# Block attention in which each image is multiplied with its own keys alone, and a buffer fill cut into eighteen pieces

## What was changed

The two images of a block are kept apart: the first one's keys lie on partitions 0 to 35 and the second one's on 64 to 99. Each matmul of energies and of attention is split into one for each image, with half the columns. The values are computed in two halves of 64 output rows. The decay and the masked energies have 36 queries per head instead of 72, on 100 partitions. The gates' matmul takes all 112 rows, 96 of them zero. The fill of `slots` goes out in eighteen transfers, each behind a count of emptied projection banks, and so do the rows of padding of `out` (two) and expert 0's weights. The ranks of the first four batches go through the projection banks and are copied to SBUF by ScalarE. Constants and buffers follow the new layout.

```diff
+KEYS = 64 + SEQ
...
-    m, n = np.arange(BLK)[:, None], np.arange(BLK)[None, :]
-    keep = (n >= m) & (n // SEQ == m // SEQ)
-    c[:BLK, _C["diff"]] = (n - m) * keep
-    c[:BLK, _C["keep"]] = keep
+    m, n = np.arange(SEQ)[:, None], np.arange(SEQ)[None, :]
+    for at in (0, 64):
+        c[at:at + SEQ, _C["diff"]] = (n - m) * (n >= m)
...
-        hold1 = sb("hold1", [P, 2 * NTOK])
-        xnT = hold1[0:HALF, :].rearrange("p (f n) -> p f n", f=2)
+        hold1 = sb("hold1", [P, 2 * NTOK + 64 - SEQ])
+        xnT = hold1[0:HALF, 0:2 * NTOK].rearrange("p (f n) -> p f n", f=2)
...
-        decay = sb("decay", [BLK, HEADS, BLK])
-        ed = sb("ed", [BLK, 2, PAIRS, 2 * BLK])
-        vp = [sb(f"vp{w}", [BLK, 2 * PAIRS, 4 * HD]) for w in range(2)]
+        decay = sb("decay", [KEYS, PAIRS, 2, 2, SEQ])
+        ed = sb("ed", [KEYS, PAIRS, 4 * SEQ])
+        vp = [sb(f"vp{w}", [P, 2 * PAIRS, 4 * HD]) for w in range(2)]
+        ranked = sb("ranked", [P, 4 * E])
...
-        ps_p = bank[3]
-        ps_o = bank[4][0:HALF, 0:2 * BLK]
+        ps_s = bank[2]
+        ps_p = [trio[:, 0, :], trio[:, 1, :]]
...
+            if n in PLACE_AT:
+                values = (("r", PLACE_AT[n]),) + values
...
-            sp.dma_start(slots[0:FILLED, :].rearrange("(p f j) d -> p f (j d)", p=P, f=FILLS),
-                         zin[0][:, :, :].rearrange("p j d -> p (j d)").unsqueeze(1)
-                         .broadcast_to([P, FILLS, SJ * ROW])).then_inc(slots_clear, 16)
-            sp.dma_start(out[NTOK:NTOK + CAP, :].rearrange("(p j) d -> p j d", j=SJ),
-                         zin[0][0:SP_, :, 0:D]).then_inc(pads_out, 16)
+
+            empty_rows = slots[0:FILLED, :].rearrange("(p f j) d -> p f (j d)", p=P, f=FILLS)
+            for i in range(2 * FILLS):
+                sp.wait_ge(ring_taken, 2 + 5 * i // 3)
+                part = slice(i % 2 * P // 2, (i % 2 + 1) * P // 2)
+                sp.dma_start(empty_rows[part, i // 2, :],
+                             zin[0][part, :, :].rearrange("p j d -> p (j d)")).then_inc(slots_clear, 16)
+            for i in range(2):
+                sp.wait_ge(ring_taken, 2 + 5 * (2 * FILLS + i) // 3)
+                part = slice(i * SP_ // 2, (i + 1) * SP_ // 2)
+                sp.dma_start(out[NTOK:NTOK + CAP, :].rearrange("(p j) d -> p j d", j=SJ)[part],
+                             zin[0][part, :, 0:D]).then_inc(pads_out, 16)
+
+            def apart_in_time(e, i):
+
+                if isinstance(e, int) and e == 0:
+                    sp.wait_ge(ring_taken, 36 + 2 * i)
...
+            for w in range(2):
+                pool.memset(g1[w][0:HALF, :], 0.0).then_inc(pads_zero, 1)
+            pool.memset(wg2_s[0:HALF, :], 0.0).then_inc(pads_zero, 1)
+            pool.memset(hold1[0:HALF, 2 * NTOK:], 0.0).then_inc(pads_zero, 1)
...
-            pool.wait_ge(slots_clear, 16)
...
             def scatter(t):
+                pool.wait_ge(slots_clear, 16 * 2 * FILLS)
...
-                               item(("v", n))[0:BLK, 0:D].rearrange("p (j x d) -> p j x d", x=2, d=HD),
+                               item(("v", n))[:, 0:D].rearrange("p (j x d) -> p j x d", x=2, d=HD),
...
+            def ranks_out(i):
+                src = item(("r", i))
+                need(act, slot_ready, i)
+                act.activation(ranked[:, 0:E * (BATCH[i][1] - BATCH[i][0])], src[:, 0:E * (BATCH[i][1] - BATCH[i][0])],
+                               ACT.Copy).then_inc(ranked_ready, 1)
+                act.wait_ge(ranked_ready, i + 1)
+                act.sem_inc(ring_taken, 1)
...
-                dve.tensor_tensor(ed[:, :, :, :], trio[0:BLK, :, 0:4 * BLK].rearrange("p j (f n) -> p f j n", f=2),
-                                  decay_v, ALU.mult).then_inc(ed_ready, 1)
+                dve.tensor_tensor(ed[:, :, :], trio[0:KEYS, :, 0:4 * SEQ], decay_v, ALU.mult).then_inc(ed_ready, 1)
...
-                dve.scalar_tensor_tensor(gos[0:HALF, :, n * BLK:(n + 1) * BLK], gate[c % 2][:, :, i * BLK:(i + 1) * BLK], 1.0,
-                                         ps_o.rearrange("p (f n) -> p f n", f=2), ALU.add,
-                                         ALU.mult).then_inc(go_ready, 1)
+
+                for f in range(2):
+                    ins = dve.scalar_tensor_tensor(
+                        gos[0:HALF, f, n * BLK:(n + 1) * BLK].rearrange("p (x n) -> p x n", x=2),
+                        gate[c % 2][:, f, i * BLK:(i + 1) * BLK].rearrange("p (x n) -> p x n", x=2), 1.0,
+                        duo[0:HALF, :, f * SEQ:(f + 1) * SEQ], ALU.add, ALU.mult)
+                ins.then_inc(go_ready, 1)
...
-                pe.matmul(out_[0:HALF, 0:CHUNK], wg2_s[HALF:HALF + G, f * HALF:(f + 1) * HALF],
-                          g1[c % 2][HALF:HALF + G, :], start=True, stop=True).then_inc(ring_full, 1)
+                pe.wait_ge(pads_zero, 4)
+                pe.matmul(out_[0:HALF, 0:CHUNK], wg2_s[:, f * HALF:(f + 1) * HALF], g1[c % 2][:, :], start=True,
+                          stop=True).then_inc(ring_full, 1)
 
             def values(n):
+
                 out_ = item(("v", n))
                 for k in range(2):
-                    mm = pe.matmul(out_[0:BLK, 0:D], xnT[:, k, n * BLK:(n + 1) * BLK], wv_s[:, k, :], start=(k == 0),
-                                   stop=(k == 1))
+                    for x in range(2):
+                        at = n * BLK + x * SEQ + k * NTOK
+                        mm = pe.matmul(out_[64 * x:64 * x + 64, 0:D], hold1[0:HALF, at:at + 64], wv_s[:, k, :],
+                                       start=(k == 0), stop=(k == 1))
                 mm.then_inc(ring_full, 1)
 
-            items = {"q": query, "k": key, "g": gates, "v": values}
+            def ranks(i):
+                n = BATCH[i][1] - BATCH[i][0]
+                part = 0 if n == 4 else 1
+                out_ = item(("r", i)) if i < NB - 2 else ps_p[i - (NB - 2)]
+                pe.wait_ge(counts_ready, i + 1)
+                pe.wait_ge(half_ones, 2)
+                pe.matmul(out_[:, 0:E * n], tri_h[:, :], cnt[part][:, :, 1:n + 1], start=True, stop=False)
+                pe.matmul(out_[:, 0:E * n], ones_h[:, :], upto[part][:, :, 0:n], start=False,
+                          stop=True).then_inc(ring_full if i < NB - 2 else places_done, 1)
+
+            items = {"q": query, "k": key, "g": gates, "v": values, "r": ranks}
 
             def energy(n):
+
                 c, i = n // CB, n % CB
                 if i == 0:
                     pe.wait_ge(ring_taken, ORDER[("q", c, 1)] + 1)
                 need(pe, ed_ready, n)
-                cols = slice(i * BLK, (i + 1) * BLK)
                 for f in range(2):
                     for j in range(PAIRS):
                         rows_ = slice(32 * j, 32 * j + 32)
-                        mm = pe.matmul(trio[0:BLK, j, f * 2 * BLK:(f + 1) * 2 * BLK], kT[c % 2][f][rows_, cols],
-                                       qm[c % 2][f][rows_, :, cols], start=True, stop=True)
+                        for x in range(2):
+                            at = i * BLK + x * SEQ
+                            keys = SEQ if x else 64
+                            mm = pe.matmul(trio[64 * x:64 * x + keys, j, f * 2 * SEQ:(f + 1) * 2 * SEQ],
+                                           kT[c % 2][f][rows_, at:at + keys],
+                                           qm[c % 2][f][rows_, :, at:at + SEQ], start=True, stop=True)
                 mm.then_inc(energy_done, 1)
 
             def attention(n):
+
                 pe.wait_ge(ring_taken, ORDER[("v", n)] + 1)
                 pe.wait_ge(ed_ready, n + 1)
                 need(pe, go_ready, n)
                 for f in range(2):
                     for odd in range(2):
                         for j in range(PAIRS):
-                            mm = pe.matmul(ps_o[32 * j:32 * j + 32, f * BLK:(f + 1) * BLK],
-                                           vp[n % 2][:, PAIRS * f + j, 2 * HD * odd:2 * HD * (odd + 1)],
-                                           ed[:, f, j, odd * BLK:(odd + 1) * BLK], start=(odd == 0),
-                                           stop=(odd == 1))
+                            for x in range(2):
+                                rows_ = slice(64 * x, 64 * x + SEQ)
+                                mm = pe.matmul(duo[32 * j:32 * j + 32, x, f * SEQ:(f + 1) * SEQ],
+                                               vp[n % 2][rows_, PAIRS * f + j, 2 * HD * odd:2 * HD * (odd + 1)],
+                                               ed[rows_, j, (2 * f + odd) * SEQ:(2 * f + odd + 1) * SEQ],
+                                               start=(odd == 0), stop=(odd == 1))
                 mm.then_inc(av_done, 1)
...
```

More of the change, by code:

```diff
@@ L78 @@
 _at = 0
-for _name, _n in (("ident", P), ("mask", 2), ("tri", P), ("diff", BLK), ("keep", BLK), ("iota", E), ("ids", NT),
+for _name, _n in (("ident", P), ("mask", 2), ("tri", P), ("diff", SEQ), ("keep", SEQ), ("iota", E), ("ids", NT),
```

(83 more changed lines are left out.)

## The program it belongs to

```python
h = patches(x) @ W.T + b                                   # (64, 36, 192)
a = layernorm(h)
q, k, v = (silu(a @ w) for w in (Wq, Wk, Wv))              # 12 heads of 16
energy = einsum("bhnd,bhmd->bhnm", q, k) * decay           # decay[n, m] = exp(log_slope * (n - m)), 0 for n < m
out = einsum("bhnm,bhmd->bhnd", energy, v)
out = layernorm((out * sigmoid(a @ Wg1 @ Wg2)) @ Wo, ln_w, ln_b)
h = h + out
z = layernorm(h)
top_i, w = top2(softmax(z @ gate_w.T))                     # at most cap = 720 tokens for an expert
buf = zeros(8 * cap, 192).at[slot of (token, choice)].set(z)
y = buf + (silu(g) * u) @ w2       with g, u = rmsnorm(2 * buf) * norm_w @ w13
h = h + weighted sum of each token's two rows of y
```

## The kernel as it stood

| | |
|---|---|
| Median of 3 runs | 384.05 us |
| The profiled execution | 383.64 us, its span 381.8 us |
| Mean granted TensorE clock in it | 0.975 |
| PE (TensorE matmuls) busy | 351.5 us, 92% of the span |
| DVE (VectorE) busy | 201.6 us, 53% |
| ACT (ScalarE) busy | 179.5 us, 47% |
| POOL (GpSimd) busy | 148.0 us, 39% |
| From 140 to 160 us: PE, DVE, ACT busy | 20.00, 12.78, 12.17 of 20 us |
| From 140 to 160 us: granted clock, DMA share | 1.00, 0.14 |

### One profiled run, no edit

How to read it: one execution, slowest core, us unless ns; L and a number is a source line. 1 busy time by engine, 2 the same in 40 slices (tenths; PEclk the granted TensorE clock), 3 DMA queues, 4 the chain that set the end, 5 groups by cost and what they waited for, 6 DMA issues and landing times.

```text
span 381.8 us, 9816 instructions
## 1 busy us (share of the span) xinstructions
PE 351.5 (92%) x3486; PEld 300.7 (79%) x3489; DVE 201.6 (53%) x644; ACT 179.5 (47%) x460; POOL 148.0 (39%) x144
## 2 busy tenths in 40 slices
PE   4899999999999999994699999999999999999960
PEld 4799967767766676672259999999999999999950
DVE  0455656265585657678836545463555544453210
ACT  0151062445556656635454655555555646544220
POOL 3001075010174272377700361808163452708441
PEclk9999999999999999998699999999999999999995
DMA  6955796000010110111177473745645464604221
GB/s 208 282 160 174 293 370 153 2 2 2 2 56 33 54 62 16 64 65 55 64 202 216 94 150 86 146 99 86 134 54 136 92 139 91 90 1 46 24 29 19
DMA packets 28915, 38.66 MB, mean 101 GB/s; under 512 B 4339, under 2 KB 19987, under 8 KB 28883
## 3 DMA queue, kind: packets, MB, share of 16 engines
q1 hardware_dynamic: 17695, 28.98, 26.2%
q0 software_dynamic: 8640, 8.06, 13.5%
q10 hardware_dynamic: 2548, 1.19, 1.3%
HBM read 23.00 MB, written 15.22 MB: 100 GB/s over the span
## 4 chain that ended last, share of the span: by engine, by line
PE 87%; DMA 3%; DVE 3%; issue 2%; POOL 1%; ACT 1%; SPq 0%; POOLq 0%; DVEq 0%
PE bank L1234 24%; PE trio L1246 16%; PE bank L1033 9%; PE bank L1066 8%; PE bank L1088 6%; PE trio L1103 5%; PE bank L1114 5%; PE bank L1216 3%; PE bank L1082 3%; DMA hold<-xT 2%; PE bank L1129 2%; PE bank L1130 2%; PE trio L1175 2%; PE trio L1043 1%; DMA slots<-zrow,slot_at 1%
## 5 line engine op out<-in xcount | busy, mean ns | idle before, releaser
L508 POOL DMA_INDIRECT out<-hold,si x48 | 76.0, 1584 | 107.3 <-ACT hold L682 98.1
L1246 PE MATMUL trio<-w_s,hold 128*120 128x192 f32 x384 | 65.2, 326 | 1.1 <-DVE hold L993 1.1
L1234 PE MATMUL bank<-z_hi_s,w_hi_s 64*128 64x360 f32 x192 | 63.0, 328 | 0.5 <-DVE z_lo_s L964 0.3
L1246 PEld LDWEIGHTS trio<-w_s,hold 128*120 128x120 f32 x384 | 61.8, 183 | 1.6 <-DVE hold L993 1.4
L1234 PE MATMUL bank<-z_lo_s,w_hi_s 64*128 64x360 f32 x192 | 62.1, 323 | 0.0
L1234 PE MATMUL bank<-z_hi_s,w_lo_s 64*128 64x360 f32 x192 | 62.0, 323 | 0.0
L675 ACT ACTIVATE hold<-bank 128x360 f32<-128x360 f32 x64 | 30.2, 472 | 54.2 <-PE bank L1234 54.2
L1033 PE MATMUL bank<-wT_s,hold 128*128 128x192 f32 x216 | 39.4, 344 | 6.3 <-DMA hold<-xT 6.3
L1033 PEld LDWEIGHTS bank<-wT_s,hold 128*128 128x128 f32 x216 | 37.8, 202 | 6.8 <-issue 4.9
L481 POOL DMA_INDIRECT slots<-zrow,slot_at x36 | 36.4, 1010 | 10.7 <-issue 9.4
L1234 PEld LDWEIGHTS bank<-z_hi_s,w_hi_s 64*128 64x128 f32 x192 | 35.3, 184 | 3.2 <-issue 2.6
(11 more groups left out here) (152 smaller groups left out, 740.4 us busy)
## 6 DMA issues: line engine op xcount, KB each, us to landing
hold<-xT SPq DMA_DIRECT2D x18, 384.0 KB, 3.2
slots<-zin SPq DMA_DIRECT2D x1, 4728.0 KB, 15.6
zin<-slots SPq DMA_DIRECT2D x16, 277.0 KB, 4.9
w_r<-w13T SPq DMA_DIRECT2D x8, 384.0 KB, 4.6
w_s<-w2T SPq DMA_DIRECT2D x8, 384.0 KB, 4.8
w_r<-w13T SPq DMA_DIRECT2D x8, 256.0 KB, 4.8
out<-h SPq DMA_DIRECT2D x3, 384.0 KB, 2.8
w_r<-w13T SPq DMA_DIRECT2D x8, 128.0 KB, 4.7
```

The lines of the kernel that those rows point to most:

```text
L508: pool.indirect_dma_start(out=out, in_=yo[u][:, j, :], in_offset=None, out_offset=bass.IndirectOffsetOnAxis(ap=si[u][:, j:j + 1], axis=0), ...
L1234: mm_g = pe.matmul(ps_g[s % 2][:, 0:MOV], w[lower, c, mine], z[lower, c, cols], **ends)
L1246: mm = pe.matmul(ps_y[j % 2][0:SP_, 0:D], act_h[:, c, j * SP_:(j + 1) * SP_], w2_s[u][:, c, :], start=(c == 0), stop=(c == HC - 1))
```

## Forecast, written ahead of the run

TensorE was taken to set the pace through the attention: 384.05 - 15.4 (energy and attention matmuls) + 2.1 (tile shape) + 2.5 (late starts and waits) = about 373.5 us, range 366 to 390.

## Timing with the edit

The kernel now needs 1.3% less time.

The changed kernel takes 378.9 us, the median of 4 runs (378.63 to 379.73), beside 383.94 us for the kernel before in the same session. The ratio is 0.9868, with a 95% interval of 0.9856 to 0.9880: 5.0 us less (1.3%), where 10.5 us less was forecast. The profiled execution took 378.97 us, its span 376.6 us.

The account below looks back on a forecast made before the run.

Parts of the forecast that it names:

- energy matmuls, split by image: Energies of each attention block: six matmuls side by side instead of three, 0.24 us less a block.
- the attention matmuls: Masked energies times values in each block: six side by side at their columns' price, 0.24 us less a block.
- change of tile shape: TensorE between values and projection: one more change of the array's tiles, 0.15 us each, about +2.1 us net.
- strongest way to the other side: TensorE's instructions set the pace: 48 attention matmuls at 26 ns take 1.26 us, kernel 392 to 404 us; slower had 0.27.
- what the padded gates give back: Gates' matmul in 14 of 28 blocks: padding saves one change of tile shape, 0.15 us each.
- The 2.5 us held back for late starts and waits: Attention blocks: 2.5 us added for 36-column matmuls not all starting in time and some waits on ScalarE.
- The fill: Fill of `slots`, 4.7 MB: TensorE did not wait for it; eighteen pieces finish before the first scatter, worth nearly nothing.
- The mask: VectorE's mask in the attention: falls from 1.05 us to nearly half; VectorE isn't the limit before the tail.
- the gate product in two pieces: VectorE's split gate product: takes back perhaps 0.15 us of what the mask saves.

## Review

### Why the prediction missed: the gain was half of the forecast

**The cause of the gain.** The kernel became 5.0 us faster, from 383.9 to 378.9 us, because TensorE bounds the attention and its energy matmuls, split by image, take 0.42 us a block in place of 0.65, 7.4 us over 32 blocks. These times fit six matmuls at a time in place of three. This was forecast, with 7.7 us.

**The step that failed: the attention matmuls.** The forecast took six of the attention matmuls, the product of the masked energies with the values, to run side by side as well, at the price of their columns, and gave them the same 0.24 us a block (7.7 us). They fell by 0.07, from 0.63 to 0.56, which is 2.2 us. At 36 columns their number binds, not their columns: with half of the matmuls left out the piece took 0.39 us, with half of the columns left out it still took 0.53. The 48 matmul records cost some 8.5 ns each with their weight loads (an estimate: 0.56 us less 0.15 for the change of tile shape), where their columns alone would allow 5 (30 ns for six side by side; both are estimates). The energies, with 24 records and twice the columns each, stay above that price, at 0.42 us beside 0.20. The forecast named a price by the record as its strongest way to the other side, but at 26 ns a record; by the forecast's own reading 72 columns in three tiles give that figure (20 ns, and 6 of the 0.15 us), and the bound lay in between.

**The change of tile shape.** In these traces TensorE loses time where the matmuls' tiles change shape. Forecast: one more from the values to the projection, 0.15 us each, less what the padded gates give back, +2.1 us. Measured: 0.18 to 0.20 us in each of 28 blocks (5.0 us), less 0.16 us in 14 (2.2 us), +2.8 us. With the values in full-width matmuls the projection fell from 1.15 to 0.97 us, and the kernel took 376.4 us.

**The sum.** The forecast's own terms come to 373.25 us, which it gave as 373.5. Measured, 7.4 + 2.2 - 2.8 = 6.8 us by the pieces; the attention ends 5.8 us earlier, so about 1 us went into small waits; 0.5 us is lost between the attention and the experts. The 2.5 us held back for late starts and waits covered only part of the 5.5 us that the attention matmuls failed to bring. Nor would a cheaper block have brought its whole gain: with the values in full-width matmuls a block was 0.14 us shorter still, but GpSimd's scatters entered the chain of waits, and the kernel gained 2.5 us where 5.2 were expected.

**The fill.** The forecast said that cutting the fill into pieces is worth nearly nothing. For the kernel before that holds (384.6 us with the spreading alone, beside 384.06). For the changed one it is wrong by 11.3 us: with the transfers issued early in one piece each, it took 390.2 us, slower than before the change. TensorE paused for 1.05 us in the midst of a group of matmuls, and in that trace (399.97 us) its granted clock then was 0.50 in place of 1.00 for some 45 us. The executions behind the 390.2 us had less of that: a mean granted clock of 0.949, beside 0.976 in the changed kernel, is some 20 us more at half the clock (an estimate, with no clock but 1.00 and 0.50, as in the traces). With the fill in one piece near 70 us, the pause came there, 1.42 us long, with the clock at 0.50 for 34 us from 2 us after it, and the kernel took 395.8 us.

The forecast looked at who waits for the fill, and nobody does. What the fill holds back, as the traces read, is TensorE's instructions. The pause is charged to no semaphore. The two pauses are 768 of TensorE's records apart, with three of the instruction queue's pieces between them, 256 records each: both lie at the same place of a piece, as they would at its end. The next piece had begun 2.0 and 2.5 us later than in the changed kernel, behind the fill (for the fill near 70 us the DMA engines were 96% full), and TensorE went on 1.3 and 1.4 us after it had landed. The changed program takes a piece every 5.1 us in the mean (60 to 172 us); the one before takes one every 9.4 us (65 to 168 us), and there the same fill delayed one by 3.5 us without harm. That the low clock is the pause's doing is less sure: it followed both pauses, but with half of the attention's columns left out the clock fell without one. Both parts of the change are needed: the split brings the time, and the spreading keeps it.

**VectorE.** The mask was forecast at nearly half of 1.05 us and took 0.61; the gate product in two pieces took back 0.15 us, as forecast, and VectorE's busy time fell from 201.6 to 190.0 us. As forecast, the end did not hang on it in the attention.

### What to carry to other kernels

Splitting small matmuls over more tiles of the array paid here where the columns bound (the energies, 0.65 to 0.42 us) and hardly where the records did (the attention, 0.63 to 0.56); price it as the larger of the columns (divided by the tiles that work side by side) and the number of records (some 8.5 ns each here, with its weight load), and add 0.15 to 0.20 us, as here, for each change of tile shape, also for the group that follows the one you split. A transfer of 4.7 MB that nobody waited for was followed by a stop of TensorE in the midst of its matmuls, for 1.05 and 1.42 us: where a change multiplies an engine's instructions, look in the trace for pauses charged to "issue" inside a group, at the instruction queue's pieces around them, and at the granted clock behind them. Cutting the transfer into pieces with counts between took both away here. And a shorter block pays only until another engine's work ends last, as GpSimd's scatters did here from 149.7 us on, where 2.5 us came of 5.2.

### What the runs showed of the hardware that was not expected

- A pause of TensorE of 1.05 or 1.42 us under one DMA transfer of 4.7 MB was followed by a granted clock of 0.50, for 44 and 34 us, though TensorE was busy 20.00 of 20 us from 80 to 100 us, within the first of these stretches. Of the 16.9 us lost with the later fill the pause itself is 1.42.
- The instruction queue moved pieces of 16,384 bytes, three of them for 768 of TensorE's records. Where the fill was in one transfer a piece began 2.0 and 2.5 us later than in the changed kernel; TensorE stopped, and went on 1.3 and 1.4 us after it had landed.
- The same transfer, issued at the same place, stopped TensorE for 1.05 us in the changed kernel and did not stop it in the one before, where TensorE's busy time from 60 to 64 us was 3.88 of 4.00 us and its clock 1.00. It came to its 993rd record, behind which the changed kernel had stopped, at 70.0 us, 4 us after the piece held back by the fill had landed.
- With half the attention's columns left out, TensorE had less to do and the kernel still took 384.4 us in its one run, against 378.9: the granted clock from 160 to 180 us was 0.51 instead of 0.87, and it fell while the attention still ran.
